# Second attention of a four-layer transformer: the next layer's keys leave PSUM by one VectorE addition in the next batch's first group

### Which function is being tuned?

```python
x = x + _L0_xattn_ref(_layernorm(x), ctx_1024, ctx_1024)
x = x + _L0_ffn_ref(_layernorm(x), ...)
x = x + _L1_xattn_ref(_layernorm(x), ctx_1024, ctx_1024, ...)     # the stage of the change
x = x + _L1_ffn_ref(_layernorm(x), ...)
x = x + _L2_xattn_ref(_layernorm(x), ctx_1024, ...)
...
def _L2_xattn_ref(x, knowledge_embeddings, Wq, bq, Wk, bk, Wv, bv, Wo, bo):
    Q = _split_heads(x @ Wq.T + bq, N_HEADS)
    K = _split_heads(knowledge_embeddings @ Wk.T + bk, N_HEADS)   # the keys of the change
    ...
```

### What does the change do?

ScalarE no longer empties the bank in group 3 of batch b. VectorE does so in group 0 of batch b + 1, behind its subtraction for that group, with one addition of 128x512 elements; the bias is read as a broadcast operand. ScalarE's own `evacuate_keys` stays for the other layers' keys.

```diff
@@ ScalarE, attention(...), step(b, p, has), loop over g @@
                         if g == 1 and has(2):
                             copy_input(ph, b + 2, p)
-                        if g == 3 and next_keys and has(0):
-                            evacuate_keys(2, b, p, A_BANK)
                         if g in (1, 3) and ph == "attn1" and isinstance(b, int) and b == 0:
                             place_keys(1, B - 2 + g // 2)
@@ VectorE @@
+            def evacuate_keys(i, b, p, bk):
+                hold(dve, k_ps, b + (B * i + 1))
+                hold(dve, k_split, b + (B * (i - 1) - 1))
+                dve.tensor_tensor(k_raw[:, p, :, :], bk[:, :].rearrange("p (g k) -> p g k", g=NG),
+                                  bk_rep[:, i - 1, :].unsqueeze(2).to_broadcast([P, NG, P]), ALU.add).then_inc(k_evac, 1)
+
             def attention(ph, before, marks, begun=False):
...
                         if has(0):
                             shift(b, g, n)
+                        if g == 0 and ph == "attn1" and has(-1):
+                            evacuate_keys(2, b - 1, 1 - p, A_BANK)
                         if g == 0 and has(-2):
                             dve.wait_ge(s["oq_ps"], of(ph, "oq_ps", b - 2))
```

### Where does the old version spend its time?

The page is one execution under the profiler, slowest core; times in us unless marked ns, Lnnn a source line. Parts: engine busy times, 40 slices in busy tenths (PEclk is TensorE's granted clock), DMA queues, the critical chain, the costliest instruction groups (busy, mean ns, idle before and its releaser), DMA issues.

```text
span 901.2 us, 18828 instructions
## 1 busy us (share of the span) xinstructions
PE 658.0 (73%) x5176; PEld 548.9 (61%) x5179; DVE 641.9 (71%) x2671; ACT 576.6 (64%) x1311; POOL 359.1 (40%) x421
## 2 busy tenths in 40 slices
PE   5377855579989677676766644373399889999998
PEld 5255533456668566565655522163398666799998
DVE  2988899558852699998999999959732678433332
ACT  2767746678865678876878833222055698777875
POOL 5433235747742465654656644428200433000000
PEclk9679975569999889978899955565599899999999
DMA  5260000000031000000000020000006000000000
GB/s 128 14 187 1 1 0 1 0 1 1 1 74 22 1 1 2 1 2 1 1 1 1 7 78 11 1 1 0 1 1 186 2 2 1 1 4 7 3 6 7
DMA packets 33034, 17.15 MB, mean 19 GB/s; under 512 B 11781, under 2 KB 29757, under 8 KB 32957
## 3 DMA queue, kind: packets, MB, share of 16 engines
q1 hardware_dynamic: 32957, 16.26, 7.4%
HBM read 13.63 MB, written 0.52 MB: 16 GB/s over the span
## 4 chain that ended last, share of the span: by engine, by line
PE 42%; DVE 31%; issue 11%; ACT 10%; POOL 3%; SPq 1%; DVEq 1%; ACTq 0%; DMA 0%; POOLq 0%
DVE sb_shared L1964 9%; PE bank L1070 7%; PE bank L1078 6%; DVE sb_v L1957 6%; PE bank L915 3%; PE bank L783 3%; PE bank L794 3%; PE bank L897 2%; PE bank L730 2%; DVE sb_shared L2111 2%; DVE sb_ec L2109 2%; PE bank L1145 2%; PE bank L718 2%; ACT sb_k_st L1273 2%; PE bank L692 1%
## 5 line engine op out<-in xcount | busy, mean ns | idle before, releaser
L1964 DVE MATCH_REPLACE8 sb_shared<-sb_v,sb_shared 128x128 f32<-128x128 f32 x512 | 135.3, 275 | 0.1
L1957 DVE MAX8 sb_v<-sb_shared 128x8 f32<-128x128 f32 x512 | 110.3, 277 | 14.5 <-ACT sb_shared L1424 8.9
L512 POOL TENSOR_TENSOR sb_rstd<-sb_ve,sb_minus_half 128x1 f32<-128x1 f32 x48 | 26.6, 554 | 208.9 <-DVE sb_ve L1667 198.6
L915 PE MATMUL bank<-sb_w,sb_hT 128*128 128x128 f32 x512 | 74.2, 291 | 32.7 <-ACT sb_id_rep L1433 32.7
L915 PEld LDWEIGHTS bank<-sb_w,sb_hT 128*128 128x128 f32 x512 | 67.0, 204 | 36.6 <-ACT sb_hT L1416 36.4
L1531 ACT ACTIVATE sb_k_part<-bank,sb_b_col 128x128 f32<-128x128 f32 x256 | 70.7, 383 | 27.7 <-PE bank L1070 27.6
L1828 DVE TENSOR_REDUCE sb_mx<-bank 128x4 f32<-128x512 f32 x96 | 65.6, 684 | 30.8 <-PE bank L730 30.5
L897 PE MATMUL bank<-sb_xr,sb_w 128*128 128x128 f32 x512 | 76.3, 297 | 0.7 <-DVE sb_x_res L1873 0.7
L2060 DVE SCALAR_TENSOR_TENSOR sb_x_res<-bank,sb_gates,sb_x_res 128x128 f32 (+1 forms) x64 | 22.5, 351 | 69.7 <-PE bank L1078 69.6
L897 PEld LDWEIGHTS bank<-sb_xr,sb_w 128*128 128x128 f32 x512 | 68.6, 208 | 5.8 <-issue 5.7
L1070 PE MATMUL bank<-sb_xnT,sb_w 128*128 128x128 f32 x512 | 70.3, 282 | 0.0
(11 more groups left out here) (301 smaller groups left out, 1681.7 us busy)
## 6 DMA issues: line engine op xcount, KB each, us to landing
sb_w<-in_L_ffn_w SPq DMA_DIRECT2D x16, 256.0 KB, 5.3
sb_w<-in_L_ffn_W SPq DMA_DIRECT2D x16, 256.0 KB, 5.1
sb_k_st<-sb_k_part SPq DMA_DIRECT2D x32, 64.0 KB
sb_w<-in_L_ffn_W_down SPq DMA_DIRECT2D x2, 456.0 KB
sb_w<-in_L_ffn_W_up SPq DMA_DIRECT2D x1, 682.0 KB
sb_ctx_tok<-in_ctx SPq DMA_DIRECT2D x1, 512.0 KB, 4.1
sb_x_res<-in_x SPq DMA_DIRECT2D x1, 512.0 KB, 5.4
out<-sb_x_res SPq DMA_DIRECT2D x8, 64.0 KB, 1.6
```

Of the source, the lines that this page charges most:

```text
L915: ins = pe.matmul(Y_BANK[1][:, 0:D], hT[:, e % 2, c, :], w2[:, e, c, :], start=(c == 0), stop=(c == NC - 1))
L1957: found[j] = own.mark(dve.max(v8[:, r, j, rnd, :], src[:, r, j, :]))
L1964: taken[j] = own.mark(dve.match_replace(sel[:, r, j, :], v8[:, r, j, rnd, :], src[:, r, j, :], TAKEN))
```

### What were the times without the change?

| | before |
|---|---|
| time, median of three runs | 908.28 us (904.64 to 908.92) |
| profiled execution: own time / span | 903.19 us / 901.2 us |
| TensorE busy | 658.0 us (73%) |
| VectorE busy | 641.9 us (71%) |
| ScalarE busy | 576.6 us (64%) |
| GpSimd busy | 359.1 us (40%) |
| key copies of ScalarE (L1298), all layers | 96, of 128x128, median 367 ns each |
| VectorE subtraction from PSUM (L1836), all plain attentions | 96, of 128x512, mean 685 ns each |
| in 180 to 265 us: busy TensorE / VectorE / ScalarE / GpSimd | 73.1 / 61.2 / 66.5 / 51.7 us of 85 |

### What was predicted before the run?

TensorE was taken to set the pace in the middle batches. First batch -1.0, middle batches +0.8 and late end +1.2 gave +1.0 us on 908.3; the likeliest time was named as 909.0 us, range 905.0 to 912.5.

### Did it help?

The kernel needs nearly the same time, 0.35% more.

The changed kernel takes 910.12 us (median of 20 runs, 907.45 to 912.17) against 906.77 us of the kernel before (median of 20, 902.60 to 909.81). The ratio is 1.0035, with a 95% interval of 1.0024 to 1.0047: slower by 3.2 us, 2.2 to 4.3. The profiled executions are 7.1 us apart by their spans (901.2 and 908.3 us), but single executions of one kernel spread by as much, so the stage is compared piece by piece.

The account below looks back on a forecast made before the run.

Parts of the forecast that it names:

- ScalarE's copies are off the chain in the middle: Middle batches of the second attention: TensorE sets the pace, so freeing ScalarE's four copies (1.14 us) buys nothing.
- The addition costs 0.69 us: VectorE: one added 128x512 addition from PSUM, priced at 0.69 us by the subtraction of the same size.
- TensorE loses 0.1 to 0.2 us per batch: Fourth group's scores wait for VectorE's later subtraction: 0.1 to 0.2 us in each of some six batches, +0.8 us.
- the 0.65 us: VectorE in a middle batch: maximum moves from 223.4 to about 224.05, subtraction's end from 224.8 to about 225.45.
- The late end: Last batch: the experts' first normalized tokens and TensorE's transpose of them come 1.6 us later, counted as 1.2.
- The first batch gains 1.0 us: First batch only: the chain passes through ScalarE's copies, with key placements queued behind; about 1.0 us comes off.
- The rival: VectorE becomes the limit, every batch lengthens by 0.69 us, about 914 us with the late end; slower by over 0.5%: 0.13.

### Why was the prediction right in kind and too small in size?

The forecast was 909.0 us, 905.0 to 912.5, with "within 0.5%" as the likeliest outcome. The measured 910.12 us lie in the range, and +0.35% is within 0.5%. But the sum was forecast as +1.0 us, and it came to +3.2 us by the runs (2.2 to 4.3) and to +4.0 us by the stage in the two traces. That the time named lies so near is in part luck: it stood on 908.3 us, the median of three runs, where the median of twenty is 906.77; with the same sum on that it would have been 907.8. (On 908.3 the sum gives 909.3 and not 909.0.)

**The main cause is the place of the addition in VectorE's order.** Put behind the first group's subtraction, it waits for the key projection while the reciprocal, the normalization of the attention's output and the variance in that group, which need nothing of it, stand behind it. With the addition moved behind that small work, nothing else changed, the three steady middle batches (3rd to 6th key projection) went from 28.04 to 26.43 us (26.41 before), the end of the stage from 10.71 to 8.79 us (8.81 before), and the kernel to a ratio of 0.9982 to the kernel before (0.9959 to 1.0004) in place of 1.0035 (1.0024 to 1.0047). From the second key projection to the experts' first products the loss went from 4.5 us to 0.7.

Point by point:

- *ScalarE's copies are off the chain in the middle, so freeing them buys nothing there.* Right. ScalarE did 7.5 us less work, and no middle batch became shorter: with the addition moved behind the small work the steady ones take 8.8 us as before.
- *The addition costs 0.69 us, like the subtraction of the same size.* Right: 0.69 us in each of the eight.
- *It makes VectorE late, and TensorE loses 0.1 to 0.2 us per batch at the fourth group's scores, +0.8 us in all.* The mechanism was right, the term mis-sized: the 2nd to the 6th projection took 2.60 us more, in four batches and not in the six that were counted (behind the 6th, where no more inputs are turned, nothing was lost). The three steady batches lost 1.63 us. Of these 0.80 are VectorE's lateness, 0.27 per batch, and they lie where the forecast put them: the fourth group's scores start 4.24 us behind their projection in place of 3.95. The other 0.83 come from a step that the forecast did not take: it carried the 0.65 us forward as a shift of every VectorE operation at its old length. But the input's normalization, 0.38 to 0.77 us in the four middle batches before, is an operation that GpSimd can hold up. Late by 0.7 to 1.0 us it missed the gap between two GpSimd operations, steps of its split of the keys, which had moved less (in the steady batches by under 0.1 us from the projection), and took 1.26 to 1.32 us in three of four batches. With those GpSimd operations left out it took 0.34 us, and a batch 9.06 us in place of 9.47.
- *The same, where the batch loop is entered.* The forecast priced this batch like the others, and it lost 0.97 us, by the same two causes: with the two later steps of that split left out it lost 0.59, so 0.38 are the collision. With the addition moved behind the small work 0.66 us stayed, because the input's normalization, 1.33 us there, still met such a step. Why VectorE comes later in this batch than in the steady ones is open; the chain of waits there shows it without a releaser for 0.23 and 0.43 us.
- *The late end costs 1.6 us, counted as 1.2.* It cost 1.90. The delay of the experts' first tokens was 1.44 us, near the 1.6; discounting it was the error. The other 0.46 us are TensorE's last transpose and projection at half clock. With the last batch alone given back to ScalarE the end took 8.82 us again. The wait without the addition, put into the kernel before, made the end 0.83 us longer.
- *The first batch gains 1.0 us.* Measured 0.52, and not settled: this stretch ran from 8.72 to 12.08 us over the six traces. ScalarE's copies did leave the chain there, and with them a wait of TensorE of 0.67 us, but TensorE's own steps, at half clock, took their place (0.73 us for scores that take 0.43 at full clock). In the three traces where this batch began at full clock, TensorE waited 0.32 us for ScalarE with the addition on VectorE (twice), and 1.71 us with the copies on ScalarE and VectorE's wait alone, so the gain is there and its size changes with the clock.
- *The rival, that VectorE becomes the limit and every batch lengthens by 0.69 us.* It was nearer in size than the forecast in the middle (0.65 us on average from the 2nd to the 6th projection), but not in kind: in the steady batches VectorE has the room, as the moved addition shows.

What the chip does here, as this case shows it: when the input's normalization meets a GpSimd operation that is running or starts with it, it ends 0.07 to 0.09 us after that operation and takes 0.38 to 1.37 us. The one exception met the last 0.15 us of an operation and took the 0.34 us that it takes undisturbed. In the Trainium skill, "SBUF — State Buffer", section "Who interferes with whom", a VectorE operation in a two-port mode, which `tensor_scalar`, the form of this normalization, can enter, contends with GpSimd for a pair of ports that the first to issue keeps for its whole instruction, while the other is blocked; the traces agree (0.02 us behind the start of a GpSimd operation of 1.26 us: 1.32 us; 0.13 us ahead of one: 0.34 us), but for one start recorded 0.01 us ahead of a GpSimd operation, which was held up all the same (1.37 us). The same section says that a VectorE operation with at most one input in SBUF, outside the two-port modes, doesn't contend; the addition, with one input in PSUM and one in SBUF, took 0.69 us in all eight places, beside running GpSimd work or not.

### What carries over to other kernels?

An operation that must wait for another engine belongs behind everything in its engine's order that needs nothing of it; here, standing behind 0.6 us of such work instead of ahead of it turned a loss of 4.5 us behind the first batch into one of 0.7. When an engine is made later by a change, don't carry its operations forward at their old length: look up which of them ran in the gaps of an engine that can hold them up, and whether the shift moves them out of the gap. And idle time on an engine pays for new work only from the moment when that work's input is there, not from the moment when the idle time begins.

### What was not expected of the hardware?

A shift of some 0.7 us made a VectorE operation that takes 0.34 us undisturbed, and took 0.49 in the kernel before, into one of 1.32 us, because it began 0.02 us behind a GpSimd operation instead of ending in the 0.18 us gap ahead of it. GpSimd pays far less the other way: where the normalization came first, the GpSimd operation behind it took 1.32 us in place of 1.26. The granted clock of TensorE at the end of the stage fell from full speed (2.4 GHz) to half some 0.3 us into a wait of 1.01 us, with a wait of 1.46 us shortly ahead of it, earlier than in the kernel before. The two steps behind it took 0.46 us more; that the late VectorE brought the fall about is argued from this order and not shown. The experts' first normalization also meets a GpSimd operation, and does so in both kernels: it took 1.11 us before and 1.05 after, and ended 0.09 and 0.08 us behind that operation, so this cost is no part of the change.
